# A graph layer on one core: how e is made, loaded and interleaved ahead of panel 2

## The diff under test

The statistics of x, the means' and the deviations' reciprocals are worked out one to three groups of tiles ahead; h is one ScalarE activation per tile (scale and bias from them) instead of two VectorE passes per group. h of two tiles is transposed at a time, the products with the weights take the upper and the lower half of the partitions in turn, and VectorE makes e in one pass per tile. The diagonals are read as rows and transposed by TensorE. There are six groups instead of seven; x is loaded ahead of adj. Panel 1's gathers are cut into three parts (4, 3 and 3 groups), between which the main steps of panel 0 stand. The lo steps of panel 0 come last; panel 2 is loaded, gathered and turned with the lo tiles last. GpSimd's sums of h and beta into x come after the turns of panel 1.

```diff
@@ -22,8 +22,8 @@
 MAIN = 16
 LO_STEPS = BLOCKS // 2
 SPLIT = OCT
-PRE_GROUPS = [4, 4, 4, 4, 8, 8, 8]
-PRE_MAX = max(PRE_GROUPS)
+PRE_GROUPS = [4, 4, 8, 8, 8, 8]
+X_LOADS = [1, 2, 4, 6]
 EPS = 1e-5
...
+        h_sb = sb("h_sb", [P, tiles, d])
...
+        hT1 = nat[:, 1, tiles - 2:tiles, :].rearrange("p b (t a) -> p b t a", a=P)
+        wts = sb("wts", [P, 2, d])
+        diag = sb("diag", [groups, GROUP * P])
+        coef = sb("coef", [P, SUB, groups])
...
+        hT1_ps = [b[:, :].rearrange("p (t a) -> p t a", a=P) for b in bank[4:6]]
+        e_ps = [[bank[2 * b + c][:, 0:4 * d].rearrange("p (t c) -> p t c", c=d) for c in range(2)] for b in range(2)]
+        coef_ps = bank[7][:, 0:tiles].rearrange("p (u s) -> p u s", u=SUB)
...
+        def order(k):
+
+            first = list(range(LO // GROUP))
+            rest = list(range(LO // GROUP, groups))
+            return rest + first if k == 2 else first + rest
...
-            x_load(0)
+            for i in range(len(X_LOADS)):
+                x_load(i)
             for g in range(groups):
                 load(0, g)
-                if g + 1 < n_pre:
-                    x_load(g + 1)
             for g in range(groups):
+                if g == groups - 1:
+                    sp.wait_ge(e_ok, n_pre)
                 load(1, g)
             for k in range(2, panels):
-                sp.wait_ge(lo_done, k - 1)
-                for g in range(groups):
-                    if GROUP * g == LO:
+                for g in order(k):
+                    if g == 0:
+                        sp.wait_ge(lo_done, k - 1)
+                    if g == LO // GROUP:
                         sp.wait_ge(p2_done, k - 1)
                     load(k, g)
...
+            for side, w in enumerate((w_u, w_i)):
+                for c in range(2):
+                    pool.dma_start(wts[half(c), side, :], w).then_inc(wts_in, 16)
...
+            pool.wait_ge(turned, 2 * groups)
+            for i, t in enumerate(range(0, tiles, LO)):
+                rows = x_sb[:, t:t + LO, :]
+                nc.gpsimd.tensor_tensor(rows, rows, h_sb[:, t:t + LO, :], ALU.add).then_inc(y_step, 1)
+                pool.wait_ge(y_step, 2 * i + 1)
+                nc.gpsimd.tensor_tensor(rows, rows, bet[:].unsqueeze(1).broadcast_to([P, LO, d]),
                                         ALU.add).then_inc(y_step, 1)
...
+            act.dma_start(par[:, 0, :], par_u.partition_broadcast(P)).then_inc(par_in, 16)
+            act.dma_start(par[:, 1, :], par_i.partition_broadcast(P)).then_inc(par_in, 16)
+            act.dma_start(diag[0:users_at, :], diag_u.rearrange("(s j) -> s j", j=GROUP * P)).then_inc(diag_in, 16)
+            act.dma_start(diag[users_at:groups, :], diag_i.rearrange("(s j) -> s j", j=GROUP * P)).then_inc(diag_in, 16)
...
+            nc.scalar.activation(sd1[:, 0:1], eps[:, 0:1], ACT.Sqrt).then_inc(warm, 1)
+            act.wait_ge(warm, 1)
...
+            def pre_relu(g):
+                act.wait_ge(nb1_ok, g + 1)
+                for t in range(pre_at[g], pre_at[g + 1]):
+                    i = nc.scalar.activation(h_sb[:, t, :], x_sb[:, t, :], ACT.Relu, bias=nb1[:, t:t + 1],
+                                             scale=rs1[:, t:t + 1])
+                i.then_inc(h_ok, 1)
...
             def pre_copy(g):
                 act.wait_ge(hT1_done, g + 1)
...
+                if g >= 2:
+                    act.wait_ge(hw_done, g - 1)
+                nc.scalar.copy(hT1[:, g % 2, 0:PRE_GROUPS[g] // 2, :],
+                               hT1_ps[g % 2][:, 0:PRE_GROUPS[g] // 2, :]).then_inc(hT1_ok, 1)
...
             pre_sd(0)
...
             pre_sd(1)
...
+            pre_relu(0)
             for g in range(2, n_pre):
...
+                pre_sd(g)
+                pre_copy(g - 2)
+                pre_relu(g - 1)
+            pre_copy(n_pre - 2)
+            pre_relu(n_pre - 1)
+            pre_copy(n_pre - 1)
...
+            def pre_stats(g):
+                dve.wait_ge(x_in[sum(g >= end for end in X_LOADS)], 16)
+                for t in range(pre_at[g], pre_at[g + 1]):
+                    step(nc.vector.bn_stats(st1[:, t, :], x_sb[:, t, :]))
                 dve.wait_ge(step1, steps[0])
...
+                for t in range(pre_at[g], pre_at[g + 1]):
+                    i = nc.vector.bn_aggr(mv1[:, t, :], st1[:, t, :])
+                i.then_inc(var1_ok, 1)
+
+            def pre_scale(g):
+                at = slice(pre_at[g], pre_at[g + 1])
+                dve.wait_ge(sd1_ok, g + 1)
+                step(nc.vector.reciprocal(rs1[:, at], sd1[:, at]))
                 dve.wait_ge(step1, steps[0])
...
+                nc.vector.scalar_tensor_tensor(out=nb1[:, at], in0=mv1[:, at, 0], scalar=-1.0, in1=rs1[:, at],
+                                               op0=ALU.mult, op1=ALU.mult).then_inc(nb1_ok, 1)
...
+            def pre_coef():
+                dve.wait_ge(par_in, 16 * 2)
+                nc.vector.tensor_tensor(parp[:], par[:, :, 0], par[:, :, 1], ALU.mult).then_inc(parp_ok, 1)
+                dve.wait_ge(parp_ok, 1)
+                dve.wait_ge(coef_done, 1)
+                for side, at in ((0, slice(0, users_at)), (1, slice(users_at, groups))):
+                    nc.vector.tensor_scalar(coef[:, :, at], coef_ps[:, :, at], parp[:, side:side + 1], None,
+                                            ALU.mult).then_inc(coef_ok, 1)
 
...
-                size = PRE_GROUPS[g]
-                e = e_sb[:, pre_at[g]:pre_at[g + 1], :]
+                dve.wait_ge(coef_ok, 2)
...
+                                                       scalar=coef[:, at % SUB, at // SUB:at // SUB + 1],
+                                                       in1=h_sb[:, at, :], op0=ALU.mult, op1=ALU.add)
+                i.then_inc(e_ok, 1)
 
             def turn(k, g):
-                dve.wait_ge(p1_done, groups * k + g + 1)
...
+            pre_stats(0)
+            pre_stats(1)
+            pre_scale(0)
+            pre_stats(2)
+            pre_scale(1)
+            pre_coef()
+            pre_stats(3)
+            pre_scale(2)
             pre_e(0)
...
+            pre_stats(4)
+            pre_scale(3)
+            pre_e(1)
+            pre_stats(5)
+            pre_scale(4)
+            pre_e(2)
+            pre_scale(5)
+            pre_e(3)
+            turn(0, 0)
+            pre_e(4)
+            turn(0, 1)
+            turn(0, 2)
+            pre_e(5)
+            for g in range(3, 6):
+                turn(0, g)
...
             turn_g(0)
...
+            for g in range(6, groups):
+                turn(0, g)
             for k in range(1, panels):
...
+                at = groups - 1 if k == 1 else 7
+                for g in order(k)[0:at]:
                     turn(k, g)
                 turn_g(k)
-                for g in range(7, groups):
+                for g in order(k)[at:]:
                     turn(k, g)
...
+            def pre_coef():
+                pe.wait_ge(diag_in, 16 * 2)
+                for u in range(SUB):
+                    i = nc.tensor.transpose(coef_ps[:, u, :], diag[:, u:GROUP * P:SUB], ident[0:groups, 0:groups])
+                i.then_inc(coef_done, 1)
...
-                for t in range(PRE_GROUPS[g]):
...
+                if g >= 2:
+                    pe.wait_ge(hT1_ok, g - 1)
+                for t in range(PRE_GROUPS[g] // 2):
+                    at = pre_at[g] + 2 * t
+                    i = nc.tensor.transpose(hT1_ps[g % 2][:, t, :], h_sb[:, at:at + 2, :].rearrange("p t c -> p (t c)"),
+                                            ident[:])
...
             def pre_weights(g):
...
+                    pe.wait_ge(wts_in, 16 * 4)
...
+                    pe.wait_ge(e_ok, g - 1)
                 pe.wait_ge(hT1_ok, g + 1)
...
                 for t in range(PRE_GROUPS[g]):
-                    i = nc.tensor.matmul(e_ps[:, t, :], hT1[:, t, :], w, start=True, stop=True)
+                    c = t % 2
+                    i = nc.tensor.matmul(e_ps[g % 2][c][:, t // 2, :], hT1[half(c), g % 2, t // 2, :],
+                                         wts[half(c), side, :], start=(t < 2), stop=True, skip_group_check=True)
                 i.then_inc(hw_done, 1)
+
+            def pre_gather(g):
+                pe.wait_ge(e_ok, g + 1)
+                for a in range(pre_at[g] // GROUP, pre_at[g + 1] // GROUP):
+                    gather(0, a)
...
             def gather(k, g):
                 pe.wait_ge(loaded[k % 2][g], 16 * (k // 2 + 1))
-                if k >= 2 and g == 0:
+                if k >= 2 and g == order(k)[0]:
...
             def lo_step(k, r):
                 if r == 0:
-                    pe.wait_ge(turned, groups * k + LO // GROUP)
+                    pe.wait_ge(turned, groups * (k + 1) if k == 2 else groups * k + LO // GROUP)
...
             pe.wait_ge(ident_ok, 1)
             pre_transpose(0)
+            pre_coef()
             pre_weights(0)
...
+            pre_transpose(1)
+            pre_weights(1)
```

(184 more changed lines are left out.)

## What the kernel has to compute

```python
# x: 5120 x 64, adj: 5120 x 5120, all float32; users = 2048, items = 3072
h = jnp.maximum(_layernorm(x), 0.0)
u = par_u[0] * par_u[1] * (diag_u[:, None] * h[:2048] @ W_u) + h[:2048]
i = par_i[0] * par_i[1] * (diag_i[:, None] * h[2048:] @ W_i) + h[2048:]
e = jnp.concatenate([u, i], axis=0)
g = adj @ (adj.T @ e)
out = x + _layernorm(g) * gamma + beta + h
```

## The kernel as it stood

| what | value |
|---|---|
| median of 3 runs | 422.41 us (422.13 to 422.56) |
| the profiled execution's own time | 422.58 us |
| its span in the profile | 420.8 us |
| PE busy | 385.0 us (91%) |
| PEld busy | 224.7 us (53%) |
| DVE busy | 270.6 us (64%) |
| ACT busy | 79.7 us (19%) |
| POOL busy | 18.1 us (4%) |
| HBM read | 106.29 MB |

### One profiled run, no edit

How to read it: one execution, slowest core, us unless ns; L and a number is a source line. 1 busy time by engine, 2 the same in 40 slices (tenths; PEclk the granted TensorE clock), 3 DMA queues, 4 the chain that set the end, 5 groups by cost and what they waited for, 6 DMA issues and landing times.

```text
span 420.8 us, 12001 instructions
## 1 busy us (share of the span) xinstructions
PE 385.0 (91%) x5640; PEld 224.7 (53%) x5640; DVE 270.6 (64%) x265; ACT 79.7 (19%) x194; POOL 18.1 (4%) x27
## 2 busy tenths in 40 slices
PE   2877899999979999999999999999999999999950
PEld 2445566455534565566556456556555645655450
DVE  2689999930866099169539809916952990992266
ACT  2101124230006004101400600410140060042130
POOL 4313400000000000000000000000000000000000
PEclk9996999999999999999999999999999999999965
DMA  7999990009993996799399399679939929910012
GB/s 207 365 380 387 387 385 24 2 3 331 387 387 109 387 386 222 272 386 344 120 391 386 114 374 386 237 265 387 349 137 388 386 96 362 387 56 3 3 50 75
DMA packets 57201, 108.37 MB, mean 258 GB/s; under 512 B 3360, under 2 KB 5920, under 8 KB 57152
## 3 DMA queue, kind: packets, MB, share of 16 engines
q1 hardware_dynamic: 55552, 107.49, 70.1%
q0 software_dynamic: 128, 0.07, 0.2%
q10 hardware_dynamic: 1472, 0.05, 0.2%
HBM read 106.29 MB, written 1.31 MB: 256 GB/s over the span
## 4 chain that ended last, share of the span: by engine, by line
PE 80%; DVE 9%; SPq 4%; DMA 4%; ACT 2%; issue 1%; DVEq 0%; ACTq 0%
PE bank L434 37%; PE bank L442 32%; PE bank L448 8%; SPq L170 4%; DMA nat<-in_adj 3%; PE bank L425 2%; DVE nat L333 2%; DVE e_sb L328 1%; DVE st L302 1%; DVE e_sb L326 1%; DVE nat L390 1%; DVE nat L385 1%; DVE nat L395 1%; DVE h_sb L309 1%; DVE ssq L381 1%
## 5 line engine op out<-in xcount | busy, mean ns | idle before, releaser
L333 DVE STREAM_TRANSPOSE nat<-nat 128x2048 f32<-128x2048 f32 x100 | 221.7, 2276 | 103.7 <-PE bank L434 103.7
L434 PE MATMUL bank<-nat,e_sb 128*64 128x256 f32 x1600 | 183.0, 388 | 7.9 <-DMA nat<-in_adj 4.1
L442 PE MATMUL bank<-nat,g_rep 32*64 32x512 f32 x2560 | 155.5, 589 | 0.0
L434 PEld LDWEIGHTS bank<-nat,e_sb 128*64 128x64 f32 x1600 | 114.6, 139 | 76.5 <-issue 9.9
L257 ACT COPY g_rep<-g_turn 32x256 f32<-32x256 f32 x160 | 64.4, 403 | 265.9 <-DVE g_turn L339 262.3
L442 PEld LDWEIGHTS bank<-nat,g_rep 32*64 32x64 f32 x2560 | 57.8, 131 | 47.8 <-issue 43.0
L448 PE MATMUL bank<-nat,g_rep 32*64 32x256 f32 x1280 | 50.1, 374 | 0.7 <-issue 0.7
L448 PEld LDWEIGHTS bank<-nat,g_rep 32*64 32x64 f32 x1280 | 29.1, 132 | 37.3 <-issue 36.7
L412 PE MATMUL bank<-ident,h_sb 128*64 128x128 f32 x40 | 7.8, 348 | 10.6 <-DVE h_sb L316 10.6
L381 DVE TENSOR_REDUCE ssq<-nat 128x8 f32<-128x512 f32 x5 | 3.4, 681 | 19.0 <-ACT nat L270 19.0
L425 PEld LDWEIGHTS bank<-wts,hT 64*128 64x128 f32 x80 | 11.3, 219 | 4.9 <-issue 4.9
(11 more groups left out here) (34 smaller groups left out, 48.4 us busy)
## 6 DMA issues: line engine op xcount, KB each, us to landing
nat<-in_adj SPq DMA_DIRECT2D x100, 1024.0 KB, 14.1
result<-nat SPq DMA_DIRECT2D x5, 256.0 KB, 2.1
x_sb<-in_x SPq DMA_DIRECT2D x3, 256.0 KB, 11.7
x_sb<-in_x SPq DMA_DIRECT2D x4, 128.0 KB, 9.0
gam<-in_L_gnn_ln_gamma POOLq DMA_DIRECT2D x1, 32.0 KB, 6.5
bet<-in_L_gnn_ln_beta POOLq DMA_DIRECT2D x1, 32.0 KB, 7.4
coef<-in_L_gnn_diag_u ACTq DMA_DIRECT2D x1, 8.0 KB, 2.3
wts<-in_L_gnn_W_u ACTq DMA_DIRECT2D x1, 16.0 KB, 3.9
```

The source lines that it names most:

```text
L333: nc.vector.transpose(a, a).then_inc(turned, 1)
L434: i = nc.tensor.matmul(acc1[k % 2][half(c), :], e_sb[:, t, :], nat[:, k % 2, t, WH * c:WH * (c + 1)], start=(k < 2 and t == 0), stop=(t == ...
L442: return nc.tensor.matmul(h_main[q][half(c), :], g_rep[quad(q), k % 2, i, :], a, start=(k == 0 and i == 0), stop=(k == last and i == BLOCK ...
```

## On the chip

The kernel now needs 2.8% less time.

The changed kernel took 409.47 us (median of 4 runs, 408.83 to 413.86) against 422.49 us; the ratio is 0.9718, with a 95% interval of 0.9672 to 0.9763. Run again it took 411.04 us, ratio 0.9721 (0.9663 to 0.9778). The gain is 13 us, or 11.4 by the second set; 18 were forecast.

What follows compares the result with a forecast made beforehand. TensorE was taken to set the pace from panel 2 on, its start held by VectorE's chain of statistics, h and e; 17 + 1.5 - 0.5 = 18 us off 422.4 gave 404.4, predicted as 404.5 us, range 400 to 411.

Steps and rivals of the forecast that it cites:

- the steady part: From panel 2 on, TensorE sets the pace: ten gather groups 17.42 us, nine main steps 7.91 us; only its start moves.
- some 4 us: TensorE's wait for VectorE's turns, after panel 0's gathers (end near 41 us) and four groups of panel 1 (near 48).
- The way to the other side: Waits for e and turns keep the clock at half early on, costing 21 us: about 425 us; chance of slower 0.03.
- the sum: VectorE to panel 0's last turn: 43 us from 3, plus waits, near 52; overall 17 + 1.5 - 0.5 = 18 us off.
- 16 main steps and six groups end near 77 instead of 94 us: After the wait for turns, TensorE's main steps (14 us) and six gather groups (10.5 us) end sooner: 17 us off.
- panel 2's first eight loads no longer wait for the lo steps, 1 to 2 us more: At the start of panel 2's loads: freed from the lo steps, 1 to 2 us more gained, summed as 1.5.
- The third term: Panel 2's lo part needs all turns, which takes at most 0.5 us of the gain back.
- the loads of panel 1 end near 60 us as before, and don't bind: Ahead of panel 0's main steps: panel 1's loads land near 60 us and cost the forecast nothing.

## Review

### Why the direction was right and 5 us of the gain were missed

**The main cause.** The last tiles of e are ready at 39.3 us instead of 56.0, so panel 0's gathers end near 43.9 us instead of 59.5, panel 0's scatter ends sooner, and that starts the loads of panel 2. The loads of panel 1, the last of which lands at 65.5 to 66.5 us, take part of it back. With the new way of making e alone, in the old order, panel 1's gathers end 9.5 us sooner, and the kernel took 412.2 us against 422.4 (ratio 0.9765): 10.2 us, where the whole change gained 11.4 in the same runs and 13.0 in the first ones. The new order alone took 419.0 us (ratio 0.9933), 3.4 us, and that is the start of panel 2's loads ahead of the lo steps, at 90.6 us. On top of the new e the order is worth less, 1.2 us by the times (the intervals overlap) and 2.1 to 2.5 by the traces at the end of panel 2's gathers.

**Right: where the change acts, and that the rest stays.** It was said that only the start of the steady part moves. Panel 2's gathers end at 115.7 us against 127.5, and the rest takes 292.4 us against 293.3.

**Right: VectorE's work, and the new wait.** e was put at 8.5 us and measured 8.3; all of VectorE's work up to the last turn was put at 43 us and measured 41.4. A wait of "some 4 us" for the turns was forecast and measured 4.42; the size is in part luck, as both of its ends came 3 us later than forecast, and in a second trace of the same kernel it was 2.99.

**The way to the other side did not come.** It said that waits keep the clock at half for twelve of the twenty first gather groups, for 21 us. Of the twenty the first took 3.68 us and the second 2.17, the others 1.95 or less at a granted clock of 1.00; in the second trace two took 3.08 and 3.36. The half speed after a wait had been read from a gather of 3.68 us at 20 us; no wait stands ahead of that one, and the granted clock read 1.00. The gather of 3.58 us at 34.66 us, shortly behind a wait of 3.08 us, is the one where it read 0.50.

**The step that missed: "16 main steps and six groups end near 77 instead of 94 us".** They end at 81.8. First, VectorE's turns end at 55.4 us, not 52. From 3.8 us, where the first tiles of x are in, VectorE stood idle for 10.2 us, where the sum had left some 6: it waited 3.1 us for the second and third load of x, and 6.1 ahead of e for h and the products with the weights. TensorE is as late: the first transpose starts at 10.5 us against 6.9 before, as the second load of x lands at 7.5 us and VectorE takes its statistics ahead of the first group's scale, and four gathers of panel 1 end at 51.0 us, not 48. The second load is not all of it: in the second trace the first transpose started 1.3 us sooner, and the turns still ended at 55.5 us. Then the clock: after the 4.42 us wait it reads 0.50, and eight main steps took 8.51 us instead of 7.1 (1.4 us); a slow clock was named as the danger and left out of the sum. The gathers and other steps behind it took 0.4 us more than summed.

**Counted twice: "panel 2's first eight loads no longer wait for the lo steps, 1 to 2 us more".** Before, main and lo steps ended together at 94.47 us; going from there to the end of the main steps alone already holds the shift of the lo steps. By the runs, the loads of panel 2 begin at 94.47 us before, at 84.95 with the new e alone, and at 81.8 with both: 9.5 and 3.1 us, 12.6 together, where the sum had 18.5. The third term held: TensorE waits 0.47 us for the turns of the lo part. Of the 12.6 us, 0.8 were lost again up to the end of panel 2's gathers, which here ran without a wait for loads, behind gaps of 1.3 us in TensorE's work that nothing in the profile explains; 0.9 came back behind it. That makes 12.7 us less span.

**Wrong, without harm: "the loads of panel 1 end near 60 us as before, and don't bind".** In the kernel before they moved their last bytes between 64 and 65 us, too. With panel 1's gathers whole ahead of the main steps the last load landed at 66.5 us, and TensorE waited for load after load. That kernel took 410.4 us, as the changed one did (409.5 and 411.0). So two limits lie side by side: the loads, 66.5 us and then 16 us of TensorE, give 82.5; VectorE's turns, 55.4 us and then 26.4 us of TensorE at a slow start, give 81.8. The split of panel 1 swaps one for the other, and by these figures a faster e would gain nothing while panel 1's gathers stand whole; a slower one, with h back on VectorE, lost no more than 0.1 us at the start of the main steps there.

**A reason that fell: VectorE freed of h.** With h put back on VectorE, 7.2 us of work, the kernel took 411.2 us (ratio 0.9755, against 0.9718 and 0.9721; the intervals overlap), and the last e was ready 0.9 us later. So the move of h to ScalarE is not what brings e forward. What is left is the statistics ahead, x loaded ahead of adj, two buffers each for the transposes and the products, half the transposes, one pass for e, and turns put off: 3 of them now stand ahead of the last e, 6 before, which is 6.9 us of VectorE by the traces. One more stands in the traces: GpSimd's sums into x, now behind panel 1's turns, ran beside VectorE before. VectorE's sum into e over eight tiles took 1.26 us at 49.0, while GpSimd worked, and 0.69 us at 55.3, when it had ended; over all groups such excess adds up to some 2 us, as an estimate from VectorE's rows. That GpSimd is what slows it was not tested. No run took these apart; how the 16.7 us divide among them stays open.

### What to carry to other kernels

When a stage is sped up, look up when the transfers for the next one land before counting the gain: here the last load of panel 1, at 66.5 us, stood right behind the wait that was taken away. Compare like with like at the boundary (the event that starts the next loads), or a reordering is counted twice. Work moved off the engine that seems to set the pace is worth its duration only where that engine has no waits of its own to fill.

### What the runs showed of the hardware

Behind a wait of 4.42 us the granted clock read 0.50, that is 1.2 of 2.4 GHz, for the 3 us from 55 us on, and behind one of 2.99 us in the second trace 0.51. With panel 1 whole, eight waits of 0.6 to 0.8 us in a row left it at 1.00, though TensorE was idle for 5.9 of the 22.5 us from 46 to 68.5 us. Yet in the second trace it read 0.57 from 24 to 28 us, behind two waits of only 0.41 and 0.77 us, so the length of the waits alone does not sort these cases. The Trainium skill, in "TensorE: Matmul & The Clock Gate", section "What's actually happening", has two states, 1.2 and 2.4 GHz, chosen by how busy the array has been; the trace agrees with the two levels.

The first gather of panel 0 took 3.68 us against 1.95 at a granted clock that read 1.00, and in the kernel before the first two did; no row tells why.

VectorE's sum over 128x512 values, with both inputs in SBUF, took 1.26 us where a GpSimd sum of 1.27 us had begun 0.55 us earlier, and 0.69 us with GpSimd idle; no run tests the link. GpSimd's timeline of the kernel before:

```profile
48.47 1.27 POOL L211 TENSOR_TENSOR x_sb<-x_sb,h_sb 128x512 f32<-128x512 f32 x1 [4.99 <-DVE h_sb L316]
```

An activation of one 128x64 tile on ScalarE takes about 0.35 us (eight take 2.76 us in ScalarE's timeline), while VectorE's two passes for h over eight tiles take 0.69 us each. The Trainium skill, in "VectorE: DVE Perf Modes", section "The TRN2 errata", says that many small tiles pay a fixed latency for each; that fits these rows.

TensorE stood still for 0.3 to 0.5 and for 1.1 us in the first part of panel 1's scatter (scatter_first(1)) with no releaser in the profile, in both traces of the changed kernel, while panel 2 was loading. So it did with h back on VectorE, with panel 1's gathers split and whole (1.3 us each), and once for 0.6 us with the new order alone; the kernel with panel 1 whole and h on ScalarE and the one with the new e alone had none. What they are stays open, and so does what they cost; some 0.8 us fits: panel 2's gathers end 33.8 us after its loads begin in the changed kernel, against 33.0 before, 33.0 with panel 1 whole and 33.2 with the new e alone.
